# A graph network's last layer: one step less of distance on each engine of its scatter part, and the scale in the step of its own join

## The chip, the cores and the metric

The kernel runs on one core of one Trainium2 chip. The metric is the device time of one execution in microseconds (us). Five engines take part, each with its own instruction queue that runs in order: PE (TensorE), DVE (VectorE), ACT (ScalarE), POOL (GpSimd) and SP (SyncE, which here only starts transfers). They wait for one another through semaphores.

## What is computed

Four graph layers, each followed by a residual addition and a layer norm, over 50000 nodes with 128 features and 25000 edges sorted by their target. Only the last one matters here:

```python
def _L3_gnn_ref(node_feat, edge_feat, src, dst, ...):
    e = (edge_feat @ We1 + be1) @ We2 + be2
    msg = jax.nn.relu(e + node_feat[src])
    pooled = jax.ops.segment_sum(msg, dst, num_segments=node_feat.shape[0])
    h = (1.0 + eps) * node_feat + pooled
    h = jax.nn.relu(_bn(h @ Wm1 + bm1, g1, b1, m1, v1)) @ Wm2 + bm2
    return _bn(h, g2, b2, m2, v2)
x = _layernorm(x + _L3_gnn_ref(x, ...))
```

Nodes that no edge points to need no segment sum; the others, at most one to an edge, are computed in edge order and scattered to their rows of the output.

## The kernel before

All layers run one after the other, each as a pipeline over groups of 512 edges (four tiles of 128 rows); there are 49 groups (`k.NG`). The last one is `last_layer` (line 2149). It has two parts. The first gathers source rows with POOL, adds the edge part and writes messages to DRAM, while the node-wise tail `lgt` of all nodes is being finished. The second, which the change touches, is the scatter part. For each group g it does the following.

- SP: `load_s` and `load_x` load the messages and the own rows (256 KB each), `load_places` loads the 512 target row numbers into `gi_now` (line 2222). `load_places(g)` first waits until the scatter of group g-4 has landed (`put[b]`), as the buffers form a ring of four.
- PE: `turn_x` and `message` transpose both (helper at line 760), `hidden` (lines 2244, 2246) is the first matrix of the small network, `project` (lines 2256, 2257) the second one. `project(g)` waits for `y` of group g-1, because its output bank is shared.
- ACT: `copy_x`, `relu_message`, the two `relu_hidden` (line 2285), and `spread`: four squares with a row sum and a square root (lines 880, 883).
- DVE: `total` (the segment sum, a scan, line 859), `own` (line 2312), `bias_x` (line 2319), `add_x` (line 2327, the join of the network's output with the residual, which gives `y`), and `scale` (line 2333 after a reciprocal at line 889), which writes the normed rows into `gi_OUT` and raises `x4`.
- POOL: `put_rows` issues four indirect transfers (line 2188), 128 rows each, from `gi_OUT` to the output, called puts below. `put_rows(g)` waits for the row numbers and for `x4` of g.

The order is written by hand. `steps` runs a loop over steps s, and each engine has a table of pairs (distance, stage): in step s the stage works on group s minus the distance, in the order of the table. The steps ahead of the loop (12 of them) and behind it are written out, those between are a hardware loop with four steps to a turn.

The waits that matter around `add_x` and `scale` are these:

```python
def add_x(g, h, b):
    dve.wait_ge(xb, g + 1)
    need(dve, x4, g - 1)          # scale(g - 2) is done
    dve.wait_ge(out_mul, g + 1)   # project(g) is done
def scale(g, h, b):
    dve.wait_ge(put[b], h * 16 * G)   # the scatter of group g - 4 has landed
    norm.invert(dve, g, b)            # waits for the square root of g
```

Before the change the DVE works, step by step, on add_x(s-6), total(s-4), own(s-4), bias_x(s-4), scale(s-7).

Of the kernel before, what the change touches and what calls it, by code (L numbers as in the profile page):

```python
# [68 lines left out]
def rounds(at, *table):  # L69

    for line in table:
        for lag, stage in line:
            g = at(lag)
            if g is not None:
                stage(*g)
# [38 lines left out]
def need(eng, sem, value):  # L114

    if not (isinstance(value, int) and value <= 0):
        eng.wait_ge(sem, value)
# [54 lines left out]
def tiles(buf):  # L172
    return buf[:, :].rearrange("p (j d) -> p j d", j=G)
# [602 lines left out]
def edge_rows(dram, g, base):  # L776

    return dram[bass.ds(g * W + base, W), :].rearrange("(j p) d -> p j d", p=T)
# [1370 lines left out]
def last_layer(kit, k, out):  # L2149

    nc = kit.nc
    LAG, LAST_LAG = 6, 8
    RING = 4
    with ExitStack() as ctx:
        XS, EW = ([kit.sb(f"lg_{n}{b}", [T, W], F32, ctx) for b in range(RING)] for n in ("XS", "EW"))
# [12 lines left out]
        XDT, MA, MB, Y = tail.XT, tail.MA, tail.MB, tail.Y  # L2168
# [10 lines left out]
        with nc.Block() as block:  # L2179
            @block.gpsimd  # L2180
            def _(pool):
                steps(pool, k.NG, LAG, lambda at: rounds(at, [
                    (1, src_g.fed_stage(pool, lambda g, h, b: [(added, g + 1 - RING)]))]), RING)
                tail.finish(pool)
                def put_rows(g, h, b):
                    kit.hold("pool", pool, (now_in[b], (h + 1) * 16), (x4, g + 1))
                    for j in range(G):
                        pool.indirect_dma_start(out, bass.IndirectOffsetOnAxis(ap=now[b][:, j:j + 1], axis=0),  # L2188
                                                OUT[b][:, j * T:(j + 1) * T], None, bounds_check=k.N - 1,
                                                oob_is_err=False).then_inc(put[b], 16)  # L2190

                steps(pool, k.NG, LAST_LAG, lambda at: rounds(at, [(LAST_LAG, put_rows)]), RING)
                for b in range(RING):
                    pool.wait_ge(put[b], 16 * G * ((k.NG - b + RING - 1) // RING))

            @block.sync
            def _(sp):
                def load_e(g, h, b):
                    waits = [(stored[b], h * 16)] if not (isinstance(h, int) and h <= 0) else []
                    kit.hold("sp", sp, *waits)  # L2200
                    sp.dma_start(tiles(EW[b]), edge_rows(k.edge_part, g, 0)).then_inc(e_in[b], 16)

                def store(g, h, b):
                    sp.wait_ge(added, g + 1)
                    sp.dma_start(edge_rows(k.messages, g, 0), tiles(EW[b])).then_inc(stored[b], 16)

                steps(sp, k.NG, LAG, lambda at: rounds(at, [
                    (0, src_g.feed(sp)), (0, tail.load(sp)), (4, store), (LAG, tail.store(sp, out)), (1, load_e)]), RING)
                def load_s(g, h, b):
                    need(sp, m_sum, g + 1 - RING)  # L2210
                    kit.hold("sp", sp, (stored[b], (h + 1) * 16))
                    sp.dma_start(tiles(SM[b]), edge_rows(k.messages, g, 0)).then_inc(s_in[b], 16)

                def load_x(g, h, b):
                    need(sp, d_turned, g + 1 - RING)
                    need(sp, xb, g + 1 - RING)
                    sp.dma_start(tiles(XD[b]), edge_rows(k.tab[3], g, k.N)).then_inc(x_in[b], 16)

                def load_places(g, h, b):
                    waits = [(put[b], h * 16 * G)] if not (isinstance(h, int) and h <= 0) else []  # L2220
                    kit.hold("sp", sp, *waits)
                    sp.dma_start(now[b][:, :], k.last_i[:, bass.ds(g * G, G)]).then_inc(now_in[b], 16)

                steps(sp, k.NG, LAST_LAG, lambda at: rounds(at, [
                    (1, load_s), (1, load_x), (6, load_places)]), RING)

            @block.tensor
            def _(pe):
                steps(pe, k.NG, LAG, lambda at: rounds(at, [
                    (2, tail.turn(pe)), (3, tail.project(pe)), (2, tail.hidden(pe))]), RING)  # L2230
                def message(g, h, b):
                    pe.wait_ge(s_in[b], (h + 1) * 16)
                    need(pe, ms, g)
                    turn(nc, k, message_bank, SM[b], m_sum)

                def turn_x(g, h, b):
                    pe.wait_ge(x_in[b], (h + 1) * 16)
                    need(pe, xdt, g)
                    turn(nc, k, own_bank, XD[b], d_turned)

                def hidden(g, h, b):
                    pe.wait_ge(ht, g + 1)
                    need(pe, ma, g)
                    nc.tensor.matmul(a_bank[:, :], k.wm1[:, 0:D], HT[b % 2][:, :], start=True, stop=True).then_inc(ma_mul, 1)  # L2244
                    need(pe, mb, g)
                    nc.tensor.matmul(b_bank[:, :], k.wm1[:, D:2 * D], HT[b % 2][:, :], start=True, stop=True).then_inc(mb_mul, 1)  # L2246

                def project(g, h, b):
                    pe.wait_ge(ma, g + 1)
                    pe.wait_ge(mb, g + 1)  # L2250
                    need(pe, y, g)
                    if isinstance(g, int) and g == 0:
                        pe.wait_ge(tail.xt, tail.groups)
                    for j in range(G):
                        at = slice(j * T, (j + 1) * T)
                        nc.tensor.matmul(out_bank[:, at], MA[b % 2][:, at], k.wm2[:, 0, :], start=True, stop=False)  # L2256
                        last = nc.tensor.matmul(out_bank[:, at], MB[b % 2][:, at], k.wm2[:, 1, :], start=False, stop=True)  # L2257
                    last.then_inc(out_mul, 1)

                steps(pe, k.NG, LAST_LAG, lambda at: rounds(at, [  # L2260
                    (5, hidden), (3, turn_x), (3, message), (5, project)]), RING)

            @block.scalar
            def _(act):
                steps(act, k.NG, LAG, lambda at: rounds(at, [
                    (2, tail.copy_x(act)), (4, tail.spread(act)), (2, tail.relu(act, 0)), (2, tail.relu(act, 1))]), RING)
                def relu_message(g, h, b):
                    need(act, summed, g - 1)
                    act.wait_ge(m_sum, g + 1)
                    nc.scalar.activation(MS[b % 2][:, :], message_bank[:, :], ACT.Relu, bias=k.be_col[:, 0:1]).then_inc(ms, 1)  # L2270

                def copy_x(g, h, b):
                    need(act, ht, g - 1)
                    if isinstance(g, int) and g == 0:
                        act.wait_ge(tail.b_mul, tail.groups)
                    act.wait_ge(d_turned, g + 1)
                    nc.scalar.activation(XDT[b % 2][:, :], own_bank[:, :], ACT.Copy).then_inc(xdt, 1)

                def relu_hidden(n, m, mul, done):
                    def stage(g, h, b):  # L2280
                        need(act, out_mul, g - 1)
                        if isinstance(g, int) and g == 0:
                            act.wait_ge(tail.out_mul, tail.groups)
                        act.wait_ge(mul, g + 1)
                        nc.scalar.activation(m[b % 2][:, :], (a_bank, b_bank)[n][:, :], ACT.Relu, bias=k.bn1_b[:, n:n + 1],
                                             scale=k.bn1_s[:, n:n + 1]).then_inc(done, 1)
                    return stage

                def spread(g, h, b):
                    act.wait_ge(y, g + 1)  # L2290
                    norm.on_act(act, k.eps[:, 0:1], lambda j: Y[b % 2][:, j * D:(j + 1) * D], g, b)

                steps(act, k.NG, LAST_LAG, lambda at: rounds(at, [
                    (5, relu_hidden(0, MA, ma_mul, ma)), (5, relu_hidden(1, MB, mb_mul, mb)), (6, spread), (3, copy_x),
                    (3, relu_message)]), RING)

            @block.vector
            def _(dve):
# [7 lines left out]
                total = segment_sum(kit, k, dve, AG, MS, ms, summed, lambda g: [(ht, g - 1)])  # L2306
# [22 lines left out]
                def scale(g, h, b):  # L2329
# [3 lines left out]
                    v.tensor_tensor(tiles(OUT[b]), tiles(Y[b % 2]), wide(norm.rstd[b % 2]), ALU.mult).then_inc(x4, 1)  # L2333

                steps(dve, k.NG, LAST_LAG, lambda at: rounds(
                    at, [(6, add_x), (4, total), (4, own), (4, bias_x), (7, scale)]), RING)


class Tensors:
# [96 lines left out]
```

## Time and profile before

| what | us |
|---|---|
| median of the runs shown | 2627.25 |
| lowest and highest of three | 2625.13, 2634.06 |
| the profiled execution's own time | 2630.13 |
| its span, first to last instruction | 2628.4 |
| first scatter of the part, from the span's start | 2326.00 |
| last scatter issued | 2618.28 |

The span is what the trace covers; 1.7 us of the profiled execution lie around it. Times in the rows are counted from the start of the span. An engine's busy time leaves out waits and the starting of transfers, except that POOL's indirect transfers are busy time of POOL, since it makes their descriptors.

### The profile page before, as it was taken

The numbers are of one execution on the slowest core, as the hardware profiler recorded it, in microseconds if no ns is written. First come the engines' busy times: TensorE is split into PE (matmuls) and PEld (weight loads), VectorE is DVE, ScalarE is ACT, GpSimd is POOL, SyncE is SP. The second block draws the span as 40 slices with busy tenths as digits, with TensorE's granted clock in tenths as the row PEclk, the third lists the DMA queues.
The fourth block names the chain that finished last, engine by engine and source line by source line (L and its number), as shares of the span: only waits on it lengthen the run. The fifth ranks groups of instructions, "written<-read, shape, count | busy, mean of one in ns | idle before, by whom it ended". The sixth has DMA issues, their size and how long they took to land. (4 is left out here: it accounts for less than half of the span.)

```text
span 2628.4 us, 61062 instructions
## 1 busy us (share of the span) xinstructions
PE 2102.5 (80%) x12354; PEld 1602.1 (61%) x12452; DVE 2022.4 (77%) x5260; ACT 1821.0 (69%) x6996; POOL 1638.9 (62%) x1705
## 2 busy tenths in 40 slices
PE   0589999999999688868999249979997888798872
PEld 0266666666666577755555148868886565566651
DVE  6779999999999577767999878859998343477762
ACT  0379999999999477765555016549897666677762
POOL 1076777776777577727777013358784777647786
PEclk9599999999999799988999659989999999989997
DMA  1068888888788688855555009977776888754441
GB/s 38 1 207 263 263 267 265 267 263 264 254 267 272 182 242 238 236 172 134 148 144 140 16 24 304 327 210 235 233 233 198 239 250 257 229 145 123 125 120 40
DMA packets 645099, 514.94 MB, mean 196 GB/s; under 512 B 88315, under 2 KB 529010, under 8 KB 644996
## 3 DMA queue, kind: packets, MB, share of 16 engines
q1 hardware_dynamic: 600658, 426.24, 52.5%
q0 software_dynamic: 43904, 87.26, 12.7%
q10 hardware_dynamic: 462, 0.60, 0.1%
q8 instruction: 28, 0.46, 0.1%
q14 instruction: 47, 0.39, 0.1%
HBM read 259.32 MB, written 256.90 MB: 196 GB/s over the span
## 5 line engine op out<-in xcount | busy, mean ns | idle before, releaser
L2188 POOL DMA_INDIRECT out<-gi_OUT,gi_now x196 | 233.8, 1193 | 93.8 <-issue 50.0
L966 POOL DMA_INDIRECT dn_XD<-x,dn_ends x196 | 194.4, 992 | 150.4 <-DMA x_own<-dn_XD 101.9
L966 POOL DMA_INDIRECT dn_XS<-x,dn_ends x196 | 203.0, 1036 | 97.8 <-DMA dn_ends<-ends_i 51.3
L841 POOL DMA_INDIRECT lg_XS<-tab,lg_src_now x196 | 195.2, 996 | 85.7 <-issue 55.2
L1045 PE MATMUL dn_bank<-pair_mix,dn_YT 128*128 128x256 f32 x784 | 195.3, 392 | 58.3 <-DVE dn_YT L1150 58.2
L880 ACT ACTIVATE dn_sp_square<-dn_Y 128x128 f32<-128x128 f32 x784 | 230.5, 303 | 2.0 <-DVE dn_Y L1181 2.0
L823 POOL DMA_INDIRECT gc_XS<-tab,gc_src_now x196 | 197.4, 1007 | 53.9 <-issue 46.0
L823 POOL DMA_INDIRECT ga_XS<-tab,ga_src_now x196 | 186.4, 951 | 65.9 <-issue 47.2
L823 POOL DMA_INDIRECT s_XS<-tab,s_src_now x196 | 187.8, 958 | 62.0 <-issue 43.4
L1045 PEld LDWEIGHTS dn_bank<-pair_mix,dn_YT 128*128 128x128 f32 x784 | 140.9, 189 | 96.3 <-DVE dn_YT L1150 80.9
L1702 PE MATMUL ga_bank<-w_cat,ga_DFT 128*128 128x396 f32 x392 | 156.6, 523 | 7.6 <-DVE ga_Z L1781 5.1
L880 ACT ACTIVATION_READ_ACCUMULATOR dn_sp_square<-dn_Y 128x1 f32 x784 | 152.8, 195 | 0.0
L2302 DVE TENSOR_TENSOR lg_EW<-lg_XS,lg_EW 128x512 f32<-128x512 f32 x49 | 34.0, 693 | 149.6 <-DMA lg_XS<-tab,lg_src_now 149.4
L1728 ACT ACTIVATE ga_part<-ga_bank,is_type 128x128 f32<-128x128 f32 x196 | 70.7, 365 | 110.4 <-PE ga_bank L1702 106.8
L1965 POOL TENSOR_TENSOR gb_OUTN<-gb_OUT,norm 128x512 f32<-128x512 f32 x49 | 51.0, 1042 | 128.9 <-DVE gb_OUT L2050 126.5
L167 ACT ACTIVATE s_OUT<-s_Y,s_ln_shift,s_ln_rstd 128x128 f32<-128x128 f32 x196 | 80.7, 482 | 63.7 <-DVE s_ln_shift L160 62.3
L977 POOL TENSOR_SCALAR dn_STEP<-dn_ASK,rank_from 112x256 f32<-112x256 int32 x98 | 120.5, 1230 | 3.8
L2256 PE MATMUL lg_bank<-wm,lgt_MA 128*128 128x128 f32 x392 | 79.3, 284 | 42.1 <-DVE lgt_Y L2327 40.6
L1166 DVE SCALAR_TENSOR_TENSOR dn_Y<-dn_bank,dn_sp_rstd,bbar_row 128x128 f32<-128x128 f32 x392 | 109.4, 341 | 0.0
L1321 PE MATMUL lg_bank<-wm,lgt_MA 128*128 128x128 f32 x392 | 80.0, 287 | 34.7 <-DVE lgt_Y L1354 19.5
L1057 PE MATMUL dn_bank<-dn_XT,wr 128*128 128x512 f32 x196 | 105.4, 619 | 0.7 <-ACT dn_XT L1113 0.7
L880 ACT ACTIVATE dn_sp_square<-dn_bank 128x128 f32<-128x128 f32 x392 | 102.4, 283 | 0.8 <-PE dn_bank L1045 0.8
(411 smaller groups left out, 7512.6 us busy)
## 6 DMA issues: line engine op xcount, KB each, us to landing
dn_X<-x SPq DMA_DIRECT2D x98, 256.0 KB
tab<-dn_X1R SPq DMA_DIRECT2D x98, 256.0 KB
tab<-dn_H1R SPq DMA_DIRECT2D x98, 256.0 KB
tab<-dn_X2R SPq DMA_DIRECT2D x98, 256.0 KB
tab<-dn_X3R SPq DMA_DIRECT2D x98, 256.0 KB
x_own<-dn_XD SPq DMA_DIRECT2D x98, 128.0 KB
tab<-dn_HR SPq DMA_DIRECT2D x98, 128.0 KB
s_XD<-tab SPq DMA_DIRECT2D x49, 256.0 KB
```

The lines of the kernel that those rows point to most:

```text
L167: last = self.kit.nc.scalar.activation(out[:, j, :], x[:, j, :], ACT.Identity, bias=self.shift[b % 2][:, j:j + 1], scale=self.rstd[b % 2][ ...
L823: pool.indirect_dma_start(self.bufs[b][:, j * T:(j + 1) * T], None, self.table, bass.IndirectOffsetOnAxis(ap=self.now[b][:, j:j + 1], axis ...
L841: pool.indirect_dma_start(self.bufs[b][:, j * T:(j + 1) * T], None, self.table, bass.IndirectOffsetOnAxis(ap=self.now[b][:, j:j + 1], axis ...
L880: last = nc.scalar.activation(self.square[:, j * D:(j + 1) * D], tile(j), ACT.Square, accum_out=self.sums[b][:, j:j + 1])
L966: pool.indirect_dma_start(buf[b][:, j * T:(j + 1) * T], None, x, bass.IndirectOffsetOnAxis(ap=ends[b][:, j, which:which + 1], axis=0)).the ...
L977: nc.gpsimd.tensor_scalar(STEP[b][:, :], ASK[b][:, :], k.rank_from[:, 0:1], None, ALU.is_gt).then_inc(stepped, 1)
L1045: last = nc.tensor.matmul(B[2 + j // 2][:, (j % 2) * 2 * D:(j % 2 + 1) * 2 * D], YT[b][:, j * T:(j + 1) * T], k.pair_mix[:, :], start=True ...
L1057: nc.tensor.matmul(B[6][:, :], k.wr1[:, :], XT[b][:, :], start=True, stop=True).then_inc(h1_mul, 1)
L1166: last = v.scalar_tensor_tensor(Y2[b][:, j * D:(j + 1) * D], B[2 + j // 2][:, (j % 2) * 2 * D + D:(j % 2 + 1) * 2 * D], sp1.rstd[b][:, j:j ...
L1321: self.nc.tensor.matmul(self.o_bank[:, at], self.MA[b % 2][:, at], k.wm2[:, 0, :], start=False, stop=False)
L1702: nc.tensor.matmul(B[3 + j][:, 0:R * D + RH], DFT[b][:, j * T:(j + 1) * T], k.w_cat[:, :], start=True, stop=True).then_inc(z_mul, 1)
L2188: pool.indirect_dma_start(out, bass.IndirectOffsetOnAxis(ap=now[b][:, j:j + 1], axis=0), OUT[b][:, j * T:(j + 1) * T], None, bounds_check= ...
```

## The change

All distances of the scatter part become one less on every engine, which alone keeps every order and every distance between two stages. Only `scale` on the DVE becomes two less: it was one step behind the `add_x` of its group and is now in the same step, last in the table. The number of steps goes from 57 to 56. DVE's table is then add_x(s-5), total(s-3), own(s-3), bias_x(s-3), scale(s-5).

```diff
-    LAG, LAST_LAG = 6, 8
+    LAG, LAST_LAG = 6, 7
...
-                    (1, load_s), (1, load_x), (6, load_places)]), RING)
+                    (0, load_s), (0, load_x), (5, load_places)]), RING)
...
-                    (5, hidden), (3, turn_x), (3, message), (5, project)]), RING)
+                    (4, hidden), (2, turn_x), (2, message), (4, project)]), RING)
...
-                    (5, relu_hidden(0, MA, ma_mul, ma)), (5, relu_hidden(1, MB, mb_mul, mb)), (6, spread), (3, copy_x),
-                    (3, relu_message)]), RING)
+                    (4, relu_hidden(0, MA, ma_mul, ma)), (4, relu_hidden(1, MB, mb_mul, mb)), (5, spread), (2, copy_x),
+                    (2, relu_message)]), RING)
...
-                    at, [(6, add_x), (4, total), (4, own), (4, bias_x), (7, scale)]), RING)
+                    at, [(5, add_x), (3, total), (3, own), (3, bias_x), (5, scale)]), RING)
```

## Rows read from the trace of the kernel before

**Rows 1.** The page: busy time, share of the span and instructions, by engine.
```profile
PE 2102.5 (80%) x12354; PEld 1602.1 (61%) x12452; DVE 2022.4 (77%) x5260; ACT 1821.0 (69%) x6996; POOL 1638.9 (62%) x1705
```
**Rows 2.** Costliest groups, POOL, from 2300: count, busy us, mean ns, idle before, releasers.
```profile
L2188 POOL DMA_INDIRECT out<-gi_OUT,gi_now x196 | 233.8, 1193 | 93.8 <-issue 50.0 <-DVE gi_OUT L2333 37.4 <-DMA gi_now<-last_i 5.8
```
**Rows 3.** Waits from 2300 on: who waited for whom, us, times, longest.
```profile
DVE gi_sp_rstd L889 <- DMA out<-gi_OUT,gi_now: 70.7, 38, 4.7
```
**Rows 4.** Timeline, start of the part: start, us, engine, line, idle before and its releaser.
```profile
2316.24 0.69 DVE L2327 TENSOR_TENSOR lgt_Y<-lg_bank,gi_XB 128x512 f32<-128x512 f32 x1 [3.73 <-PE lg_bank L2257]
...
2319.84 0.30 ACT L883 ACTIVATE gi_sp_std<-gi_sp_sums,eps 128x4 f32<-128x4 f32 x1
...
2324.16 0.17 DVE L889 RECIPROCAL gi_sp_rstd<-gi_sp_std 128x4 f32<-128x4 f32 x1
...
2326.00 1.02 POOL L2188 DMA_INDIRECT out<-gi_OUT,gi_now  x1 [34.38 <-DVE gi_OUT L2333]
```
**Rows 5.** Timeline, three puts and a join while the part still fills.
```profile
2350.28 1.59 POOL L2188 DMA_INDIRECT out<-gi_OUT,gi_now  x1 [0.31 <-issue]
...
2352.18 1.25 POOL L2188 DMA_INDIRECT out<-gi_OUT,gi_now  x1 [0.30 <-issue]
...
2353.74 0.98 POOL L2188 DMA_INDIRECT out<-gi_OUT,gi_now  x1 [0.30 <-DVE gi_OUT L2333]
...
2353.92 0.69 DVE L2327 TENSOR_TENSOR lgt_Y<-lg_bank,gi_XB 128x512 f32<-128x512 f32 x1 [0.53 <-PE lg_bank L2257]
```
**Rows 6.** Timeline, one long cycle of the DVE and the puts beside it.
```profile
2507.00 0.18 DVE L889 RECIPROCAL gi_sp_rstd<-gi_sp_std 128x4 f32<-128x4 f32 x1 [2.19 <-DMA out<-gi_OUT,gi_now]
...
2507.21 0.69 DVE L2333 TENSOR_TENSOR gi_OUT<-lgt_Y,gi_sp_rstd 128x512 f32<-128x512 f32 x1
2507.26 1.50 POOL L2188 DMA_INDIRECT out<-gi_OUT,gi_now  x1 [0.30 <-issue]
2508.00 0.69 DVE L2327 TENSOR_TENSOR lgt_Y<-lg_bank,gi_XB 128x512 f32<-128x512 f32 x1
...
2508.60 1.28 DVE L859 TENSOR_TENSOR_SCAN gi_AG<-same,gi_AG,gi_MS 128x512 f32<-128x512 f32 x1
...
2509.07 1.61 POOL L2188 DMA_INDIRECT out<-gi_OUT,gi_now  x1 [0.31 <-DMA gi_now<-last_i]
...
2510.01 0.75 DVE L2312 SCALAR_TENSOR_TENSOR gi_HT<-lgt_XT,eps,gi_AG 128x512 f32<-128x512 f32 x1
...
2510.68 0.69 DVE L2319 TENSOR_TENSOR gi_XB<-gi_XD,bn_row 128x512 f32<-128x512 f32 x1
...
2510.98 1.25 POOL L2188 DMA_INDIRECT out<-gi_OUT,gi_now  x1 [0.30 <-issue]
...
2513.50 0.18 DVE L889 RECIPROCAL gi_sp_rstd<-gi_sp_std 128x4 f32<-128x4 f32 x1 [2.13 <-DMA out<-gi_OUT,gi_now]
```
**Rows 7.** Timeline, one short cycle of the DVE and the puts beside it.
```profile
2460.77 0.18 DVE L889 RECIPROCAL gi_sp_rstd<-gi_sp_std 128x4 f32<-128x4 f32 x1 [2.20 <-DMA out<-gi_OUT,gi_now]
2460.98 0.77 DVE L2333 TENSOR_TENSOR gi_OUT<-lgt_Y,gi_sp_rstd 128x512 f32<-128x512 f32 x1
...
2461.02 0.98 POOL L2188 DMA_INDIRECT out<-gi_OUT,gi_now  x1 [0.30 <-issue]
...
2462.31 0.98 POOL L2188 DMA_INDIRECT out<-gi_OUT,gi_now  x1 [0.30 <-issue]
2462.45 1.27 DVE L859 TENSOR_TENSOR_SCAN gi_AG<-same,gi_AG,gi_MS 128x512 f32<-128x512 f32 x1
...
2466.27 0.18 DVE L889 RECIPROCAL gi_sp_rstd<-gi_sp_std 128x4 f32<-128x4 f32 x1 [1.06 <-DMA out<-gi_OUT,gi_now]
```
**Rows 8.** Timeline: reciprocals of groups 11, 45 and 46.
```profile
2376.74 0.18 DVE L889 RECIPROCAL gi_sp_rstd<-gi_sp_std 128x4 f32<-128x4 f32 x1 [0.58 <-DMA out<-gi_OUT,gi_now]
...
2582.62 0.18 DVE L889 RECIPROCAL gi_sp_rstd<-gi_sp_std 128x4 f32<-128x4 f32 x1 [2.10 <-DMA out<-gi_OUT,gi_now]
...
2588.24 0.18 DVE L889 RECIPROCAL gi_sp_rstd<-gi_sp_std 128x4 f32<-128x4 f32 x1 [3.93 <-DMA out<-gi_OUT,gi_now]
```

## The prediction

> **What bounds the kernel now.** I read the page first, then the groups and waits of the stretch from 2300 on, then its timeline of POOL beside DVE. The page says only that no engine is busy all the time [rows 1]. The change can act only after the last layer's first part, so the stretch counts. There POOL issues 196 puts with 233.8 us of busy time [rows 2]; with 0.30 us between two puts they run without a break from the first at 2326.00 [rows 4] to the last at 2618.28. Nothing else ends late: DVE stands 70.7 us, in 38 waits, ahead of a reciprocal, for an older scatter to land [rows 3]. So the end is set by when the first put starts, and by how long a put takes.
>
> A put alone takes 0.98 us, so four with their gaps take 5.1 us. Many take more, and the timeline shows when. The put at 2507.26 starts while `scale` runs (2507.21 to 2507.90) and takes 1.50; the one at 2509.07 starts inside the scan and takes 1.61; the one at 2510.98 inside `bias_x` and takes 1.25 [rows 6]. Each ends 0.80 to 0.87 us after the end of that DVE instruction: 2507.90 + 0.87 = 2508.77, 2511.37 + 0.87 = 2512.24. A put that starts inside such an instruction is held until it ends. One that starts inside `add_x`, which reads PSUM, I find nowhere held.
>
> **A rule beside this.** The Trainium skill, SBUF — State Buffer, section SBUF: two separate sides, says that a DVE instruction with two SBUF inputs and a GpSimd instruction that reads SBUF exclude each other, and that whichever starts first keeps the port for its whole instruction. The first half agrees with rows 6. The second does not: at 2461.02 the put started 0.04 us behind `scale` and was not held (0.98), and `scale` took 0.77 for 0.69, not 0.98 longer [rows 7]. By the rule each such put would cost the DVE about 0.9 us; I go by the row.
>
> DVE and POOL thus form a cycle: reciprocal and `scale` (released by the landing of group g-4), then `add_x`, scan, `own`, `bias_x`, and POOL's fourth put of a group ends 0.87 behind `bias_x` and lands some 1.27 later, which releases the next reciprocal. In rows 6: `bias_x` ends 4.37 behind the reciprocal, 4.37 + 0.87 + 1.27 = 6.51, and the rows have 6.50. That is a long cycle. In a short one the second put of a group starts just ahead of `scale`, and then the later ones start ahead of the scan too: 0.98 each, and the cycle takes 5.50 [rows 7]. From the reciprocal of group 11 to that of 45 there are 34 cycles in 205.88 us [rows 8]; going by their lengths 21 are long (6.49 on the mean) and 13 short (5.35), 6.055 over all.
>
> **The change part by part.** *The common step less.* On SP, PE, ACT and POOL every stage moves by one, loads and puts too, so no queue's order changes; `load_places` stays behind the same loads. The step that falls away held nothing but `scale(48)` and the last puts. Cost: nothing.
>
> *The scale one step earlier, the first put.* `scale(0)` stood at the end of step 7, behind `add_x(1)` and that step's other work; now it ends the step of `add_x(0)`. Its square root is ready early: 2319.84 + 0.30 = 2320.14 [rows 4]. DVE's own work of that step ends 3.37 us behind the start of `add_x` (2508.00 to 2511.37 in rows 6), at 2319.61, so the reciprocal goes to about 2320.16 instead of 2324.16, and the first put, 1.84 later [rows 4], to 2322.0: -4.0 us. Behind it wait `add_x(1)`, then `project(2)`; `add_x(1)` slips 0.1 to 0.2 us, which `project(2)` does not see, as it stands behind `hidden` and both transposes of its step; so PE keeps its step of (2353.92 - 2316.24)/8 = 4.71 us [rows 4, 5]. While the part fills, POOL makes three puts to such a step (1.59 + 1.25 + 0.98 with gaps, 4.72) [rows 5]. It will do so again, with `scale` in the place where one is held. But before, the first put started just ahead of a scan and was free (1.02) [rows 4]; after, it starts inside one and takes what the held one of rows 5 takes, 1.59. I give back 0.6: **-3.4 us** (bounds -4.0, if it is free again, and -2.8, if the next one pays as much too).
>
> *The scale one step earlier, the cycle.* From group 11 on DVE's order is the same ring: scale, add_x, total, own, bias_x. What changes is whose group `add_x` belongs to. Before, `scale(g)` was followed by `add_x(g+2)`, whose wait on `x4` is for that very `scale`: 2507.90 to 2508.00, 0.10 us of gap [rows 6]. After, it is followed by `add_x(g+1)`, which needs `scale(g-1)`, long done. Neighbours without such a wait overlap: `own` ends at 2510.76 and `bias_x` starts at 2510.68 [rows 6]. So everything from `add_x` to `bias_x` comes up to 0.18 us earlier (below, nothing). I take 0.15, near the upper end, as the row shows the gap itself; the rest is for cycles with a smaller one. In a long cycle the end of `bias_x` sets the end: 4.37 becomes 4.22, the cycle 6.34. In a short one the next group's first put starts at 2462.31 + 2 x 1.29 = 2464.89, inside a `bias_x` that ends at 2462.45 + 2.77 = 2465.22 (2.77 from rows 6), and is held 0.2; it will be held 0.05: 5.20. The mean goes from 6.055 to 5.905. `scale(g)` also waits now for the root of a y that is one cycle old: in rows 4 the root is there 3.9 us behind the start of `add_x` (2316.24 to 2320.14) even with ACT's other work ahead of it, and `add_x` starts 0.82 into a cycle of at least 5.2, so the wait is hidden by 0.5; if ACT came later than that, each cycle would grow by the rest.
>
> *The end.* DVE's front work now runs one group less ahead of the scale, so one more cycle contains scan, `own` and `bias_x`: 35 full ones, 35 x 5.905 = 206.7 against 205.9, **+0.8**. The light cycles are two instead of three, each 2588.24 - 2582.62 = 5.62 [rows 8]: **-5.6**. Behind the last reciprocal nothing changes.
>
> Sum: -3.4 + 0.8 - 5.6 = -8.2 us, which puts the profiled execution (2630.13, of it 1.7 outside the span) at 2621.9. It lies 2.9 above the median of the runs, and the mix of long and short cycles can do that alone; against the median 2627.25 the forecast is **2619 us**, with a range of its own of 2613 to 2625 (0 to 0.18 us for the gap on some 35 cycles, and a few cycles that change kind).
>
> **The rivals.** *The gap is not won.* If `add_x` starts no earlier, the mean stays 6.055: 35 x 6.055 - 205.9 = +6.0, sum -3.0, 2624.3. For it: what I take is an overlap of 0.08 seen at other neighbours, not at this one. Against: the wait that makes the gap is gone. In the Trainium skill, VectorE: DVE Perf Modes, the section on the drain says that dropping semaphores between chained DVE instructions saves nothing; that would lead here, but rows 6 show the gap with a wait and the overlap without.
>
> *The short cycles vanish (the slower side).* In a short cycle the put at 2462.31 starts 0.14 us ahead of the scan at 2462.45 [rows 7]. With the scan 0.12 to 0.18 us earlier both start together. Who wins is settled within hundredths: 0.05 behind `scale` the put lost [rows 6], 0.04 behind it won [rows 7]. If the scan wins, the put is held to its end, the next in `bias_x`, and every cycle is long: 35 x 6.34 = 221.9, +16.0 - 5.6 - 3.4 = +7.0, 2634.3; with the gap not won as well, 35 x 6.49 gives +12.2, 2639.5. It decides from the point where fewer than 7.0/1.14 = 6 short cycles are left.
>
> *Short cycles persist.* A short cycle returns to a long one when the put held at `bias_x` pushes the next one behind the start of `scale`. With `bias_x` earlier the push is smaller. If 7 to 14 of the 21 long ones turn short, at 1.14 each, the sum is -16 to -24: 2611 to 2603.
>
> **How the numbers follow.** Forecast 0.40, gap not won 0.13, short cycles vanish 0.20, persist 0.25, anything else (ACT late, for instance) 0.02. A measurement of this kernel tells about 0.3% from no change, 7.9 us: below 2619.4 or above 2635.1. The forecast stands on the lower line, so half of it is faster: 0.20 + 0.25 = 0.45. Slower: a little under half of the vanishing case, and the rest, 0.11. Same: 0.44. The range from 2603 to 2635 leaves out the far ends of the last two rivals, about 0.17.
>
> **What would show it.** First put near 2322; three puts to a step of 4.7 us until about group 11; then `add_x` 0.08 ahead of the end of `scale`, long cycles of 6.34, short ones of 5.2, 14 or so of these among 35; two light cycles; last put near 2610. Wrong if the reciprocal's idle time names ACT instead of the scatter, if `add_x` still starts behind the end of `scale`, or if the puts behind the second one of a short cycle take over 1.2 us.

## The result, and the profile after

| | before | after |
|---|---|---|
| median, us | 2628.27 | 2638.13 |
| lowest to highest of six, us | 2625.13 to 2634.46 | 2636.18 to 2640.39 |
| the profiled execution's own time, us | 2630.13 | 2639.68 |
| its span, us | 2628.4 | 2637.8 |
| start of the first `add_x` of the part to the end of the last put, us | 303.03 | 308.08 |

The kernel became slower: the ratio is 1.0037 (95% 1.0021 to 1.0053), about +9.9 us, where -8.2 was forecast. In the two profiled executions, whose spans differ by 9.4 us, the part itself accounts for +5.05. Another 4.3 lie ahead of it: its first `add_x` comes at 2320.57 instead of 2316.24. A second profile of the kernel before, below, also began its part late, at 2320.27, and took 300.27 for it, so these 4.3 us need no change of the code; against that profile the part took 7.8 longer.

The same views after. First the page: span, busy time by engine.

```profile
span 2637.8 us, 61178 instructions
...
PE 2125.5 (81%) x12452; PEld 1603.5 (61%) x12452; DVE 2021.8 (77%) x5260; ACT 1819.3 (69%) x6996; POOL 1648.0 (62%) x1705
```

POOL is busy 9.1 us longer than in [rows 1], DVE as long as before. The group of the puts after, from 2300 on (count, busy us, mean ns, idle before, releasers):

```profile
L2188 POOL DMA_INDIRECT out<-gi_OUT,gi_now x196 | 242.9, 1239 | 89.3 <-issue 49.4 <-DVE gi_OUT L2333 29.9 <-DMA gi_now<-last_i 9.4
```

The 196 puts take 242.9 against 233.8 [rows 2]. The waits after, from 2300 on: who waited for whom, us, times, longest.

```profile
DVE gi_sp_rstd L889 <- DMA out<-gi_OUT,gi_now: 83.8, 39, 4.1
...
DVE gi_sp_rstd L889 <- ACT gi_sp_std L883: 5.4, 10, 0.6
```

DVE still waits for landings, now 83.8 us [rows 3]. The wait for ACT's square root is new, but it is small and stands only where the part fills. Timeline after, start of the part, and three puts while it fills:

```profile
2320.57 0.69 DVE L2327 TENSOR_TENSOR lgt_Y<-lg_bank,gi_XB 128x512 f32<-128x512 f32 x1 [3.52 <-PE lg_bank L2257]
...
2324.16 0.30 ACT L883 ACTIVATE gi_sp_std<-gi_sp_sums,eps 128x4 f32<-128x4 f32 x1
2324.50 0.18 DVE L889 RECIPROCAL gi_sp_rstd<-gi_sp_std 128x4 f32<-128x4 f32 x1 [0.56 <-ACT gi_sp_std L883]
...
2326.35 1.68 POOL L2188 DMA_INDIRECT out<-gi_OUT,gi_now  x1 [29.87 <-DVE gi_OUT L2333]
...
2350.21 1.42 POOL L2188 DMA_INDIRECT out<-gi_OUT,gi_now  x1 [0.31 <-issue]
2351.94 1.25 POOL L2188 DMA_INDIRECT out<-gi_OUT,gi_now  x1 [0.30 <-issue]
2353.49 1.14 POOL L2188 DMA_INDIRECT out<-gi_OUT,gi_now  x1 [0.30 <-issue]
...
2354.93 1.42 POOL L2188 DMA_INDIRECT out<-gi_OUT,gi_now  x1 [0.30 <-issue]
```

The first put comes 2326.35 - 2320.57 = 5.78 behind the first `add_x`; in [rows 4] it was 9.76. That is the forecast 4.0 earlier. It is held in the scan (1.68), and the fill makes three puts per 2354.93 - 2350.21 = 4.72, as in [rows 5]. Now one cycle of the DVE after, against [rows 6]:

```profile
2485.31 0.18 DVE L889 RECIPROCAL gi_sp_rstd<-gi_sp_std 128x4 f32<-128x4 f32 x1 [2.11 <-DMA out<-gi_OUT,gi_now]
2485.52 0.69 DVE L2333 TENSOR_TENSOR gi_OUT<-lgt_Y,gi_sp_rstd 128x512 f32<-128x512 f32 x1
2485.64 1.43 POOL L2188 DMA_INDIRECT out<-gi_OUT,gi_now  x1 [0.30 <-issue]
2486.13 0.68 DVE L2327 TENSOR_TENSOR lgt_Y<-lg_bank,gi_XB 128x512 f32<-128x512 f32 x1
2486.73 1.28 DVE L859 TENSOR_TENSOR_SCAN gi_AG<-same,gi_AG,gi_MS 128x512 f32<-128x512 f32 x1
...
2487.37 1.42 POOL L2188 DMA_INDIRECT out<-gi_OUT,gi_now  x1 [0.30 <-DMA gi_now<-last_i]
...
2488.81 0.68 DVE L2319 TENSOR_TENSOR gi_XB<-gi_XD,bn_row 128x512 f32<-128x512 f32 x1
...
2489.10 1.25 POOL L2188 DMA_INDIRECT out<-gi_OUT,gi_now  x1 [0.30 <-issue]
...
2491.59 0.18 DVE L889 RECIPROCAL gi_sp_rstd<-gi_sp_std 128x4 f32<-128x4 f32 x1 [2.10 <-DMA out<-gi_OUT,gi_now]
```

`add_x` starts at 2486.13, 0.08 ahead of the end of `scale` (2486.21), and the long cycle takes 6.28 instead of 6.50. So the gap is won as forecast. But the second put of the group starts 0.12 behind `scale` and is held (1.43), and this is so nearly everywhere. Reciprocals of groups 11, 46, 47 and 48 after:

```profile
2378.11 0.18 DVE L889 RECIPROCAL gi_sp_rstd<-gi_sp_std 128x4 f32<-128x4 f32 x1 [2.13 <-DMA out<-gi_OUT,gi_now]
...
2597.66 0.18 DVE L889 RECIPROCAL gi_sp_rstd<-gi_sp_std 128x4 f32<-128x4 f32 x1 [2.13 <-DMA out<-gi_OUT,gi_now]
...
2603.26 0.18 DVE L889 RECIPROCAL gi_sp_rstd<-gi_sp_std 128x4 f32<-128x4 f32 x1 [4.09 <-DMA out<-gi_OUT,gi_now]
2608.87 0.18 DVE L889 RECIPROCAL gi_sp_rstd<-gi_sp_std 128x4 f32<-128x4 f32 x1 [4.11 <-DMA out<-gi_OUT,gi_now]
```

From group 11 to group 46 there are 35 cycles in 219.55 us: 34 long ones (6.31 on the mean) and one short one (4.95). Before, the same 35 took 211.50 [rows 8]: 21 long ones and 14 under 6 us, among these the last one, already light (5.62). That is +8.05. From the first `add_x` to the reciprocal of group 11 it takes 57.54 instead of 60.50, -2.96; behind group 46 nothing differs. Sum +5.05, the whole of what the part lost. **So the question is why the short cycles went.**

Two distances tell it. One is that of the put behind the start of `scale`: in the traces of the two kernels and of all ten experiments below every put that started beside `scale` and at most 0.03 behind it ran unheld, of 16 at 0.04 or 0.05 six did (as in [rows 7]) and ten were held (as in [rows 6]), and from 0.06 to 0.45 all were held. The other: the reciprocal comes a nearly fixed time after the end of the put whose landing releases it. In the kernel before that time isn't the same for every group. In [rows 6] the put at 2510.98 ends at 2512.23, and the reciprocal comes 1.27 later. The reciprocal at 2507.00 was released by this put of the kernel before:

```profile
2504.42 1.25 POOL L2188 DMA_INDIRECT out<-gi_OUT,gi_now  x1 [0.30 <-issue]
```

It ends at 2505.67, and the reciprocal comes 1.33 later. Of the cycles that follow a long one, every fourth (groups 13, 17, 21, 25, 29, 33, 37: 1.33 to 1.35) is late like this, the others are at 1.25 to 1.30; and every run of short cycles began at one of the late ones, six times of seven (at 33 the put was 0.05 behind). After, groups 12 to 46 are all at 1.24 to 1.29, but for one at 1.46 (group 42), which began the one short cycle; what made that one late is open.

The DVE instructions that the two kernels issue around a scale show a difference at that spot. In the first of the four steps of a turn of the hardware loop (instructions that only wait are left out):

```
before                                        after
L2331 ISA (value of the wait for put[b])      L2331 ISA (value of the wait for put[b])
L888  REGISTER_ALU (waits for put[b])         L889  RECIPROCAL (waits for put[b])
L889  RECIPROCAL                              L2333 TENSOR_TENSOR (scale)
L2333 TENSOR_TENSOR (scale)
```

The register calculation makes the g+1 of the wait for the square root. Before, `scale(s-7)` was alone with its g in the turn's first step and had to calculate it; in the other steps `add_x` of an earlier step had done so. After, `add_x` of the same g stands in the same step, and it is never calculated behind the wait. The traces record the calculation too, though not as busy time: before, it takes 0.04 us and starts 0.08 ahead of the reciprocals of groups 13, 17, ... 37, just the late ones; after, none stands between a landing and its reciprocal. My **theory**: those 0.06 to 0.08 us, behind the landing, let the second put slip ahead of `scale` in every fourth group, and the change lost them. The **rival** is that of the prediction: the earlier `add_x` and scan close the short cycles.

### The profile page after: what moved, and what is told of

The parts are those of the page before. It is cut to its first block and busy times, and to the rows that moved or that the text cites. A ratio compares the mean times of both kernels' runs of the same rounds, so it can differ in the third digit from the quotient of the medians.

```text
span 2637.8 us, 61178 instructions
## 1 busy us (share of the span) xinstructions
PE 2125.5 (81%) x12452; PEld 1603.5 (61%) x12452; DVE 2021.8 (77%) x5260; ACT 1819.3 (69%) x6996; POOL 1648.0 (62%) x1705
## 5 line engine op out<-in xcount | busy, mean ns | idle before, releaser
L2188 POOL DMA_INDIRECT out<-gi_OUT,gi_now x196 | 242.9, 1239 | 89.3 <-issue 49.4
L2256 PE MATMUL lg_bank<-wm,lgt_MA 128*128 128x128 f32 x392 | 80.0, 286 | 51.4 <-DVE lgt_Y L2327 49.0
L1062 PE MATMUL dn_bank<-dn_H1T,wr 128*128 128x512 f32 x196 | 101.1, 598 | 0.0
```

Source lines behind the costliest of these rows:

```text
L1062: nc.tensor.matmul(B[6][:, :], k.wr2[:, :], H1T[b][:, :], start=True, stop=True).then_inc(h2_mul, 1)
```

## The experiments

**One part alone: the common step less.** The scale keeps its distance from the other stages, as before. Against the changed kernel:

```diff
-                    at, [(5, add_x), (3, total), (3, own), (3, bias_x), (5, scale)]), RING)
+                    at, [(5, add_x), (3, total), (3, own), (3, bias_x), (6, scale)]), RING)
```

> Only the common step less on every engine; scale stays one step behind the join of its group, distance 6. Theory A (a tie): in the kernel before, one cycle in four has a register calculation between the landed scatter and the reciprocal, worth 0.08 us, which lets the second put start just ahead of scale and turns long cycles of 6.49 into short ones of about 5.35; the change drops it, as add_x of the same step has already calculated the same number. Here the calculation is still needed, in another of the four steps, so about 13 short cycles in 34 and a time near 2628, 2624 to 2634. Theory B (the scan that comes earlier takes the port ahead of the second put): the wait behind scale is still there, so also near 2628. Theory C (the common shift itself, by where the loop's turn falls): all cycles long, 2636 to 2642.

Measured: 2636.08 us, ratio 1.0033 (1.0018 to 1.0048), some 8 slower than expected. In its trace the recorded calculation and the late reciprocals moved by one group, to 14, 18, 22 and so on up to 38 (1.33 to 1.36), as the first step of a turn now holds another scale. Group 22, with the put that released it:

```profile
2448.83 1.26 POOL L2188 DMA_INDIRECT out<-gi_OUT,gi_now  x1 [0.31 <-issue]
...
2451.42 0.18 DVE L889 RECIPROCAL gi_sp_rstd<-gi_sp_std 128x4 f32<-128x4 f32 x1 [2.21 <-DMA out<-gi_OUT,gi_now]
2451.64 0.76 DVE L2333 TENSOR_TENSOR gi_OUT<-lgt_Y,gi_sp_rstd 128x512 f32<-128x512 f32 x1
2451.67 0.98 POOL L2188 DMA_INDIRECT out<-gi_OUT,gi_now  x1 [0.30 <-issue]
```

Its reciprocal comes 1.33 behind the put's end, and the next put is free. Leaving out the light cycle at the end, short cycles begin only at such groups, with one exception (41). But at three of the seven (14, 18, 30) the put came 0.05 behind `scale` and lost, where before it was one of seven: 24 long cycles, 11 short. So the place of the calculation sets where short cycles begin. The 35 cycles take 214.16 us, against 211.50 before (208.79 in its second profile, below); the rest of the 8 us is not in them, and why three ties were lost is open.

**The other part alone: the scale one step earlier.** Against the kernel before:

```diff
-                    at, [(6, add_x), (4, total), (4, own), (4, bias_x), (7, scale)]), RING)
+                    at, [(6, add_x), (4, total), (4, own), (4, bias_x), (6, scale)]), RING)
```

> Only scale moves into the step of its join (7 to 6); all else, the 57 steps too, as before. Theories A and B: as with the whole change, nearly all cycles long at 6.30, 2634 to 2641. Theory C: a mix of long and short, near 2628 or, with the first put 4 us earlier, 2624.

Measured: 2637.31, ratio 1.0038 (1.0026 to 1.0049); 34 long cycles and one short, 219.56 us for the 35, the first put 5.78 behind the first `add_x`. The scale's move alone does all that the change does, and no calculation stands behind a landing here either.

**A delay without a wait.** In the changed kernel, a small memset on DVE ahead of the reciprocal:

```diff
+                    v.memset(pause[:, :], 0.0)
                     norm.invert(dve, g, b)
```

> The changed kernel with one small DVE instruction more in scale, a memset of 128x4 between the landed scatter and the reciprocal, some 0.1 us. Theory A: scale now starts behind the second put in nearly every cycle, so the cycles are short, about 5.2 instead of 6.30: 35 x 1.1 = 38 us less, 2598 to 2606. Theory B: the scan holds the put instead, cycles stay long and grow by the memset, 35 x 0.1 = +3.5, 2639 to 2644.

Measured: 2639.76, ratio 1.0035 (1.0016 to 1.0053). The trace shows why that says nothing: the memset (0.06) ran beside the reciprocal, which came 1.25 to 1.30 behind the put as ever (but for groups 42 and 43). No delay was made, so neither theory was tried.

**The reciprocal ahead of the wait.** In the changed kernel:

```diff
                 def scale(g, h, b):
+                    norm.invert(dve, g, b)
                     if not (isinstance(h, int) and h <= 0):
                         dve.wait_ge(put[b], h * 16 * G)
-                    norm.invert(dve, g, b)
```

> The changed kernel with the reciprocal ahead of the wait for the landed scatter, so that scale itself starts about 0.2 us earlier behind the landing. Theory A: scale always ahead of the second put, all cycles long, but the end of bias_x and with it the cycle comes 0.2 earlier: 6.10, 35 x 0.2 = -7, 2629 to 2633. If POOL's own time set the cycle, 2636 to 2640.

Measured: 2631.39, ratio 1.0008 (0.9995 to 1.0022). One cycle of it:

```profile
2499.57 0.69 DVE L2333 TENSOR_TENSOR gi_OUT<-lgt_Y,gi_sp_rstd 128x512 f32<-128x512 f32 x1 [2.01 <-DMA out<-gi_OUT,gi_now]
2499.92 1.20 POOL L2188 DMA_INDIRECT out<-gi_OUT,gi_now  x1 [0.30 <-issue]
...
2503.46 0.17 DVE L889 RECIPROCAL gi_sp_rstd<-gi_sp_std 128x4 f32<-128x4 f32 x1
...
2505.66 0.69 DVE L2333 TENSOR_TENSOR gi_OUT<-lgt_Y,gi_sp_rstd 128x512 f32<-128x512 f32 x1 [2.03 <-DMA out<-gi_OUT,gi_now]
```

`scale` follows the landing directly, and the put starts 0.35 behind it here, 0.13 to 0.35 in all, and loses everywhere but at group 42; 33 cycles are long, but at 6.15 instead of 6.31, as the path from the landing to the end of `bias_x` got shorter. A long cycle does follow that path, as the prediction had it.

**A pause with a wait.** In the changed kernel DVE now waits for the memset, so that the reciprocal does come later:

```diff
+                    v.memset(pause[:, :], 0.0).then_inc(paused[0], 1)
+                    dve.wait_ge(paused[0], g + 1)
                     norm.invert(dve, g, b)
```

> The changed kernel with a memset of 128x4 behind the landed scatter and a wait on it ahead of the reciprocal, so that scale really starts later, by an estimated 0.1 to 0.2 us (the memset without a wait had cost nothing). The second put starts 0.09 to 0.14 behind scale in the changed kernel, so the two come within hundredths. Theory A (a tie between scale and the second put): many cycles turn short, 5.2 for 6.30; if most do, 2600 to 2615, if half, about 2620. Theory B (the scan takes the port): all stay long and grow by the pause, 35 x 0.15 = +5, 2640 to 2645.

Measured: **2602.42**, ratio 0.9901 (0.9884 to 0.9919): more work on the path, and 1% faster than the kernel before. Its group of puts, and a cycle:

```profile
L2190 POOL DMA_INDIRECT out<-gi_OUT,gi_now x196 | 209.7, 1070 | 90.9 <-issue 58.2 <-DVE gi_OUT L2337 31.4 <-DMA gi_now<-last_i 0.6
```

```profile
2486.42 0.06 DVE L2334 MEMSET gi_pause<- 128x4 f32 x1 [0.89 <-DMA out<-gi_OUT,gi_now]
2486.51 0.18 DVE L889 RECIPROCAL gi_sp_rstd<-gi_sp_std 128x4 f32<-128x4 f32 x1
2486.69 0.98 POOL L2190 DMA_INDIRECT out<-gi_OUT,gi_now  x1 [0.30 <-issue]
2486.73 0.69 DVE L2337 TENSOR_TENSOR gi_OUT<-lgt_Y,gi_sp_rstd 128x512 f32<-128x512 f32 x1
2487.34 0.68 DVE L2329 TENSOR_TENSOR lgt_Y<-lg_bank,gi_XB 128x512 f32<-128x512 f32 x1
2487.94 1.29 DVE L859 TENSOR_TENSOR_SCAN gi_AG<-same,gi_AG,gi_MS 128x512 f32<-128x512 f32 x1
2487.98 0.98 POOL L2190 DMA_INDIRECT out<-gi_OUT,gi_now  x1 [0.30 <-issue]
...
2491.66 0.18 DVE L889 RECIPROCAL gi_sp_rstd<-gi_sp_std 128x4 f32<-128x4 f32 x1
```

Where the landing releases it directly, the reciprocal now comes 1.38 to 1.41 behind the put's end, some 0.13 later than without the pause. 31 of the 35 cycles are short (5.22 on the mean), and they all take 187.62 us instead of 219.55. The row at 2487.98 also speaks on the rival: that put starts 0.04 behind the scan and is not held. In the traces of the two kernels and of all ten experiments 32 puts started 0.04 or 0.05 behind a scan, and none of them was held. The earlier scan comes to the very edge, as I feared, but doesn't take the port.

**A pause three times as long** (three such pairs, one behind the other):

```diff
+                    v.memset(pause[:, :], 0.0).then_inc(paused[0], 1)
+                    dve.wait_ge(paused[0], g + 1)
...
+                    v.memset(pause[:, :], 0.0).then_inc(paused[2], 1)
+                    dve.wait_ge(paused[2], g + 1)
```

> The same with three memsets in a chain, about 0.4 us. Theory A: scale is behind the second put and the scan behind the third in every cycle, all cycles short at 5.2 to 5.3: 35 x 1.0 to 1.1 = 35 to 38 less than the changed kernel, 2599 to 2604, if the 0.4 us does not lengthen the steps of the fill (4.7 us with 0.5 idle). Theory B: +35 x 0.4 = 14, 2650 to 2655.

Measured: 2604.51, ratio 0.9906 (0.9889 to 0.9924): 34 short cycles and one long, 187.63 us in all. More are short, each is longer (5.33); the two even out, and the shorter pause is enough. The time lies 0.5 above the range that I had expected.

**The gap given back.** In the changed kernel `add_x` waits again for the scale right ahead of it:

```diff
-                    need(dve, x4, g - 1)
+                    need(dve, x4, g)
```

> The changed kernel with add_x made to wait for the scale right ahead of it (x4 at g instead of g - 1), as before the change. If the gap is what shortens a long cycle: long cycles of 6.48 instead of 6.30, 35 x 0.17 = +6, about 2644. If the wait costs nothing: cycles stay at 6.30 and the time near 2638.

Measured: one profiled execution, 2642.16. Three rows of a cycle of it:

```profile
2503.01 0.18 DVE L889 RECIPROCAL gi_sp_rstd<-gi_sp_std 128x4 f32<-128x4 f32 x1 [2.10 <-DMA out<-gi_OUT,gi_now]
2503.22 0.69 DVE L2333 TENSOR_TENSOR gi_OUT<-lgt_Y,gi_sp_rstd 128x512 f32<-128x512 f32 x1
...
2504.00 0.69 DVE L2327 TENSOR_TENSOR lgt_Y<-lg_bank,gi_XB 128x512 f32<-128x512 f32 x1
```

`add_x` starts 0.78 behind `scale` again, where it was 0.61, and the 35 cycles, all long, take 226.38 instead of 219.55: 6.83 / 35 = 0.195 each. In the Trainium skill, VectorE: DVE Perf Modes, section The DRAIN you can't avoid, says that leaving out semaphores between chained instructions wins nothing; it also says that an instruction that isn't held starts earlier. The first disagrees with these rows, by 0.17 of start and 0.195 of cycle; the second agrees.

This run also bears on the rival: `add_x` and the scan start as late behind `scale` as they did before the change, yet in this execution not one short cycle comes back. So it is not the earlier `add_x` that closes them.

**The kernel before once more**, unchanged, to see how far its mix varies.

> The kernel before once more, for a second profile of it. Theory A: again a mix, with the reciprocal of one group in four 0.08 us later behind its landing, and short cycles begun only there; between 8 and 18 short cycles in 35, a time between 2621 and 2634.

Measured: 2631.4 in one profiled execution; 16 short cycles, 19 long, 208.79 us for the 35 against 211.50. The late reciprocals are the same every fourth ones (1.34 to 1.36), and again short cycles begin at six of these seven, group 33 losing as before. The pattern belongs to the kernel, not to one execution.

**One register calculation.** What was left to show is that the changed kernel gets its short cycles back when a calculation stands behind the landing in one step of four again. In one step of four DVE also waits for something that has long happened, with a value that nobody calculated yet; its DVE instructions differ from the changed kernel's by one `REGISTER_ALU` between the wait for the put and the reciprocal:

```diff
+                    if not isinstance(g, int) and b == 3:
+                        dve.wait_ge(x4, g - 3)
                     norm.invert(dve, g, b)
```

> The changed kernel, with one wait more in one step of four of the hardware loop: between the wait for the landing of group g-4 and the reciprocal, DVE also waits for x4 of a scale four groups ago, which is always met. In DVE's static order this adds one register calculation (the wait's value) at the very place where the kernel before has one, and nothing else. Theory A (the 0.08 us of that calculation is what lets short cycles begin, and the change lost it): in groups 11, 15, ... 39 the reciprocal comes 1.33 to 1.36 us behind the end of the fourth put instead of 1.25 to 1.29, the put that follows starts at most 0.04 behind the scale in most of these, and 8 to 20 of the 35 cycles turn short, at 1.35 us each less: 2611 to 2627 us. Theory B (the earlier add_x closes the way into the short cycle, whatever the 0.08 does): 33 or more long cycles, 2634 to 2641.

Measured: 2623.96, ratio 0.9986 (0.9973 to 0.9999), some 13 us faster than the changed kernel by the two ratios. Timeline of group 11, with the put that released it:

```profile
2372.70 1.25 POOL L2188 DMA_INDIRECT out<-gi_OUT,gi_now  x1 [0.30 <-issue]
...
2375.37 0.18 DVE L889 RECIPROCAL gi_sp_rstd<-gi_sp_std 128x4 f32<-128x4 f32 x1 [2.28 <-DMA out<-gi_OUT,gi_now]
2375.54 0.98 POOL L2188 DMA_INDIRECT out<-gi_OUT,gi_now  x1 [0.30 <-issue]
2375.58 0.69 DVE L2335 TENSOR_TENSOR gi_OUT<-lgt_Y,gi_sp_rstd 128x512 f32<-128x512 f32 x1
...
2380.37 0.18 DVE L889 RECIPROCAL gi_sp_rstd<-gi_sp_std 128x4 f32<-128x4 f32 x1 [0.80 <-DMA out<-gi_OUT,gi_now]
2380.58 0.69 DVE L2335 TENSOR_TENSOR gi_OUT<-lgt_Y,gi_sp_rstd 128x512 f32<-128x512 f32 x1
2380.74 1.40 POOL L2188 DMA_INDIRECT out<-gi_OUT,gi_now  x1 [0.30 <-issue]
```

The put ends at 2373.95, the reciprocal comes 1.42 later, the next put starts 0.04 ahead of `scale`, and the cycle takes 5.00. So it goes at groups 11, 15, 19 and every fourth up to 39, eight of eight; 15 of the 35 cycles are short, 204.81 us. The delay here is 0.15, larger than the 0.06 to 0.08 of the kernel before and than I had expected, as a wait is added too (that for the square root now stands behind the landing as well); it loses no tie, where before one of seven was lost. That the 0.06 to 0.08 of the calculation by itself would be enough here is not shown.

**The pause on the kernel before.** The same pause as above, the scale at its old place: what is the change worth when both kernels get the delay in every step?

```diff
                     if not (isinstance(h, int) and h <= 0):
                         dve.wait_ge(put[b], h * 16 * G)
+                    v.memset(pause[:, :], 0.0).then_inc(paused[0], 1)
+                    dve.wait_ge(paused[0], g + 1)
                     norm.invert(dve, g, b)
```

> The kernel before with the pause of the run that had one memset and its wait ahead of the reciprocal. It shows what the change itself is worth once nearly all cycles are short with and without it. Theory A: the pause makes over 27 of 34 cycles short here too. Then this kernel differs from the changed one with the pause by the first put (4.0 later), one light cycle more (+5.6) and one full cycle less (-5.4), 4.2 us in all, and by the gap between scale and add_x in each short cycle (0 to 0.15, 0 to 5): 2606 to 2612 us against 2602.4. Theory B (the pause helps only with the scale in the step of its own join): a mix as before, 2620 to 2632 us.

Measured: 2619.84, ratio 0.9958 (0.9942 to 0.9974). Its group of puts:

```profile
L2190 POOL DMA_INDIRECT out<-gi_OUT,gi_now x196 | 221.2, 1129 | 95.3 <-issue 53.7 <-DVE gi_OUT L2337 39.5 <-DMA gi_now<-last_i 1.5
```

Both theories missed. The time lies 8 us above the range of A and 0.2 below that of B, and 23 of the 35 cycles are short (200.87 us): fewer than A had, more than the mix of the kernel before. Short cycles begin easily here, but break off after one to five. With the change and the same pause 31 were short, up to 16 on end. So the change is worth some 15 us once the delay is there in both, by the two ratios (2619.84 - 2602.42 = 17.4 by the medians, which come from two chips), more than the 4 to 10 I had expected.

## Why the prediction was wrong

- **First put, right.** It came 3.98 earlier against -4.0, was held in the scan (1.68 for 1.59), and the fill kept three puts to 4.72. The net to the reciprocal of group 11 is -2.96, against -3.4 with bounds of -4.0 and -2.8: a little less, as the second put was held too (1.22, where it took 1.00 before).
- **The gap, right.** `add_x` starts 0.08 ahead of the end of `scale`; long cycles went from 6.49 to 6.31, against 6.34, and giving the gap back costs 0.195 a cycle. The rival "the gap is not won" is refuted by that run.
- **The square root, right.** Past the fill the reciprocal never waits for ACT.
- **The end, right.** Two light cycles, 5.61 and 5.61 (2608.87 - 2603.26, and 5.60 ahead of it), and one full cycle more.
- **The common step less, at nothing, wrong.** No queue changed the order of its stages, as I said. But alone it measured 1.0033. It moved the register calculation to other groups, and there the tie fell the wrong way more often; in its trace that is 2.7 us of some 8 (5.4 against the second profile of the kernel before), the rest is open.
- **The step that failed: "From group 11 on DVE's order is the same ring", and with it the mean that "goes from 6.055 to 5.905".** I took the counts of long and short cycles over and shortened each kind. The order of the instructions that the profile counts as work is the same, but a register calculation, which it doesn't count, left the stretch between the landing and the reciprocal. With it went 0.06 to 0.08 us in every fourth group, and these started the short cycles. 219.55 us (34 cycles of 6.31 and one of 4.95) came in place of 35 x 5.905 = 206.7.
- **The rival that the short cycles vanish** had the outcome: under six left, every cycle long, 35 x 6.34 = 221.9 foreseen and 219.55 measured. It had it by another way, so that its time came out near is luck. I let the scan take the port ahead of the later puts of a short cycle; in the one short cycle after, those puts took 0.98 each, and with the pause they aren't held either (2487.98). Not the way through a short cycle was closed, but the entrance to it.
- **The rival that short cycles persist** did not come, and what its step is worth stays open. With the pause in every step 31 of 35 are short with the change and 23 without it. But with the entrance open in one step of four the runs of short cycles last one to three, no longer than in the kernel before. That the earlier `bias_x` pushes the next put less is an argument: I didn't vary it alone.

How near the sum is for a kernel that keeps its entrances is seen in the changed kernel with one register calculation, which has 15 short cycles. Its 35 cycles take 204.81 us, against 206.7 forecast, and in the profiled executions its part takes 293.55, 9.5 and 6.7 less than in the two of the kernel before. Its median, though, lies only 3.7 us under the kernel before (0.3 to 7.1, from the ratio's interval), against -8.2.

## What to carry to other kernels

Where two engines run in a cycle that has two lengths, the first question is not how long each is, but what starts the shorter one, and by what margin; a mean over the mix can't be carried past an edit. Here the margin was some hundredths, and instructions that no busy time shows (a register calculation, a wait) set it. In such a place a deliberate delay of about 0.13 us can be worth more than an edit that shortens the path: with the pause the changed kernel takes 2602.4 us, the lowest median of all that were run (the longer pause is within its interval), and 0.99 of the kernel before.

## What I had not expected of the hardware

- The tie between a put and `scale` turns within hundredths of a us. A put 0.03 behind `scale` runs unheld (0.98), and `scale` takes 0.75 to 0.76 for 0.69; one that is 0.06 behind is held to the end of `scale` and takes 1.5. The changed kernel, with its puts 0.08 to 0.18 behind, lost every tie but one. In the Trainium skill, SBUF — State Buffer, section SBUF: two separate sides, says that the first to start has the port for its whole instruction and the other is blocked. For a held put these rows agree. For the puts that ran unheld beside `scale` they don't: `scale` had started first and the put was not blocked, and `scale` lost at most 0.08 us (0.77 in [rows 7]), not 0.98. The prediction read the rule as if the put had been first there; by the starts it would have been the put that waits.
- A register calculation in DVE's queue, behind a wait that has just been met, delays the next instruction by 0.06 to 0.08 us; with a further wait by 0.15. A memset without a wait behind it delayed nothing here (1.25 to 1.30, against 1.24 to 1.29 without it).
- Making DVE later made POOL faster: with the pause the mean put went from 1239 to 1070 ns.
